# VectorE scales chunks 0 and 1 of a loop directly behind the sums of chunks 2 and 3

## The chip, the cores and the metric

The kernel runs on one core of one Trainium2 chip. The metric is the device time of one execution in microseconds (us), as the median of the runs: 4879.39 us over 3 runs (4878.88 to 4888.92).

The engines named below are PE (TensorE, matrix products; its weight loads are listed as PEld), DVE (VectorE), ACT (ScalarE), POOL (GpSimd) and SP (SyncE, which issues most DMAs).

## The reference, cut to what matters

The reference is a small vision tower on 64 images of 64 x 64 pixels. Its first part, a "tokenizer", is a Fourier neural operator; the other parts (attention, two expert layers, a recurrent layer) are not touched by the change.

```python
h = layer_norm(x @ fc0_w + fc0_b, ln0_g, ln0_b)          # 3 -> 32 channels, per pixel
for i in range(LAYERS):                                  # LAYERS = 4
    x1 = spectral_conv(h, w1, w2)                        # rfft2, mix 24 x 12 modes, irfft2
    x2 = jnp.einsum('bchw,oc->bohw', h, conv_w[i]) + conv_b[i]...
    h = layer_norm(x1 + x2, ln_g[i], ln_b[i])            # over the 32 channels of each pixel
    if i < LAYERS - 1: h = gelu(h)
h = gelu(h @ fc1_w + fc1_b); h = gelu(h @ fc2_w + fc2_b); h = h @ fc3_w + fc3_b
```

All data are fp32. The means of the layer norms are taken out beforehand in the weights, so that on the chip a layer norm is: square, sum over 32 channels, one over the root of it, multiply.

## The kernel before, in words

The tokenizer takes the images in 4 groups of 16 and each group in 2 units (u = 0, 1) of 8 images. For each group it runs 5 stages: the embedding (stage 0), three layers in a loop on the device (stage 1 in the code, l = 0, 1, 2), and the last layer (stage 4). Each stage runs a "main" once for each unit. So there are 4 x 5 x 2 = 40 mains: 8 of the embedding, 24 of layers in the loop, 8 of the last layer. Behind each main but those of the last layer stands a "forward" (the Fourier transform and the mixing of its modes), and behind both mains of the last layer an MLP.

A main works on 16 chunks of 128 partitions x 512 columns, c = 0 to 15. For each chunk:

- PE forms it in one of six PSUM banks (`wide[c % 6]`). In a layer that is the inverse transform (line 454) and the convolution (line 457). Line 454 is issued for an even chunk and the odd chunk behind it together, as a pair, from two halves of the partitions; each half first waits until the bank that it writes has been scaled by VectorE (`main_free`, line 453). So chunk 6 waits for the scale of chunk 0 and chunk 7 for that of chunk 1, and PE takes nothing else until both are issued. In the embedding a chunk is one product (line 447), with the same wait of its own.
- ACT squares it into `sq[c % 2]` (line 730). It waits for the sum of chunk c - 2 (`red_done`).
- DVE sums the squares over 32 channels (line 708, "sum" below).
- One over the root (`rstd`): of chunks 0 and 1, 2 and 3, 6 and 7, 10 and 11, 14 and 15 in nine small DVE operations (`newton_steps`, lines 659 to 676), which run directly behind the sum of chunk 1, 3, 7, 11 and 15. Of chunks 4, 5, 8, 9, 12 and 13 on POOL (lines 762 and 765), behind the sum of that chunk.
- DVE multiplies the chunk by it into `xn[c % 2]` and frees the bank (line 699, `scale`). It waits for `rstd` (`wait_rstd`), and for PE to have read `xn` two chunks before.
- PE transposes `xn` (line 465), five chunks behind the forming of chunks (LAG = 5). ACT applies gain, bias and GELU (line 742). In the layers of the loop PE turns the result once more (line 473) and ACT copies that (line 748).

Each engine takes its instructions in the written order, and semaphores alone join the engines. The order on DVE is that of `dve_main`, lines 704 to 719: a sum, from c = 3 on the scale of chunk c - 3 behind it, then the nine operations where they are due. In the last chunks of a main DVE and ACT also copy what PE forms for the inverse transform of the next main (line 424, line 598). The DMAs of the tokenizer are issued on SP.

The loop on DVE before:

```python
for c in range(NCH):                       # NCH = 16
    dve.wait_ge(sq_full, m + c + 1)
    if c >= 4:
        wait_rstd(dve, m, c - 4)
    dve.tensor_reduce(ssum[:, c % 4, :], ...).then_inc(red_done, 1)   # line 708
    if c >= 3:
        scale(c - 3)                                                   # line 699
    if c % 4 == 3 or c == 1:
        dve_newton(dve, m, c)                                          # lines 659 to 676
```

Of the kernel before, what the change touches and what calls it, by code (L numbers as in the profile page):

```python
# [107 lines left out]
def tokenizer(nc, t, tok, named):  # L108
# [9 lines left out]
    with ctx:  # L118
# [245 lines left out]
        def base_of(g, s, u, l=None):  # L364

            if l is not None:
                return (g * CHUNKS_GROUP + l * (UNITS * NCH) + (START + (UNITS + u) * NCH),
                        g * AX_GROUP + l * AX_LAYER + (START + AX_STAGE0 + u * (AX_LAYER // 2)))
            chunks = g * CHUNKS_GROUP + (START + (s * UNITS + u) * NCH)
            if s == 0:  # L370
                return chunks, g * AX_GROUP + (START + u * (AX_STAGE0 // 2))
            done = AX_STAGE0 + (s - 1) * AX_LAYER
            return chunks, g * AX_GROUP + (START + done + (0 if s == LAYERS else u * (AX_LAYER // 2)))
# [19 lines left out]
        def after(n, c, depth):  # L393

            return n + max(0, c - depth + 1)
# [211 lines left out]
        def drain_inverse(eng, j, g, u, stage, k):  # L607
            n = inv_of(g, u, stage)
            a, e = k // 2, k % 2
            eng.wait_ge(inv_full[j], n + (k // 2 + 1))  # L610
            copy(eng, j, zv[0:112, :, a, :, e, :],
                 aux[j][0:112, :].rearrange("p (i d r) -> p r d i", i=8, d=2)).then_inc(inv_free[j], 1)
# [66 lines left out]
        def dve_newton(dve, m, c):  # L679

            if c == 1:
                newton_steps(dve, m, c, early, m, 2, rstd_done, 4)
            else:
                newton_steps(dve, m, c, newton, (m - START) * NEWTON_OPS + (START + (c // 4) * 4 * NEWTON_OPS), 4, newton, 4)

        def wait_rstd(dve, m, c):

            if c % 4 < 2:
                dve.wait_ge(rstd_done, m + 4 * (c // 4) + 2 * (c % 4 + 1))
            else:  # L690
                dve.wait_ge(newton, (m - START) * NEWTON_OPS + (START + (c // 4 + 1) * 4 * NEWTON_OPS))

        def dve_main(dve, g, s, u, l, nxt):
            m, _ = base_of(g, s, u, l)

            def scale(d):
                wait_rstd(dve, m, d)
                dve.wait_ge(tp_full, after(m, d, 2))
                dve.tensor_tensor(xn[:, d % 2, :].rearrange("p (n c) -> p n c", c=CH),  # L699
                                  wide[d % 6][:, :].rearrange("p (n c) -> p n c", c=CH),  # L700
                                  rstd[:, d % 4, :].unsqueeze(2).to_broadcast([128, 16, CH]),
                                  ALU.mult).then_inc(main_free, 1)

            for c in range(NCH):
                dve.wait_ge(sq_full, m + c + 1)
                if c >= 4:
                    wait_rstd(dve, m, c - 4)
                dve.tensor_reduce(ssum[:, c % 4, :], sq[:, c % 2, :].rearrange("p (n c) -> p n c", c=CH), AX.X,  # L708
                                  ALU.add).then_inc(red_done, 1)
                if c >= 3:  # L710
                    scale(c - 3)
                if c % 4 == 3 or c == 1:
                    dve_newton(dve, m, c)
            for d in range(NCH - 3, NCH):
                scale(d)
                if nxt is not None:
                    drain_inverse(dve, 0, g, *nxt, 2 * (d - NCH + 3))
            if nxt is not None:
                drain_inverse(dve, 0, g, *nxt, 6)
# [114 lines left out]
        with nc.Block() as block:  # L834
# [47 lines left out]
            @block.vector  # L882
            def _(dve):
                dve.memset(xs[:, :], 0.0).then_inc(xs_zero, 1)
                for i, counter in enumerate((*aux_full, *aux_free, *inv_full, *inv_free, *row_full, *row_free, turn_full, turn_free, main_full, main_free, sq_full, red_done, var_done, rstd_done, newton, early,
                                             tp_full, tp_free, fc1_full, g1_done, fc2_full, g2_done)):
                    dve.memset(start[:, i:i + 1], 0.0).then_inc(counter, START)
                dve.wait_ge(xs_zero, 1)
                drains(dve, 0, dve_main, dve_mlp)
# [803 lines left out]
```

## Time and profile before

| what | value |
| --- | --- |
| median of 3 runs | 4879.39 us |
| the profiled execution's own time | 4884.81 us |
| its span (first to last instruction) | 4883.0 us |
| PE busy | 3992.8 us (82%) |
| DVE busy | 2321.4 us (48%) |
| ACT busy | 2100.9 us (43%) |
| POOL busy | 809.0 us (17%) |
| mean granted TensorE clock | 0.909 |

The busy time of an engine is the sum over its instructions. The shares are averages over parts of the kernel with different limits, so a stage has to be read on its own. The granted clock is a share of full speed: 1.00 is the level of 2.4 GHz and 0.50 that of 1.2 GHz.

### The profile page before, as it was taken

How to read it: one execution, taken by the hardware profiler on the slowest of the kernel's cores; microseconds unless marked ns; L12 is line 12 of the kernel's file. 1: busy time of each engine (PE TensorE's matmuls, PEld its weight loads, DVE VectorE, ACT ScalarE, POOL GpSimd, SP SyncE). 2: the span in 40 equal slices, each digit the busy share in tenths (PEclk: the TensorE clock that was granted, in tenths of full speed). 3: DMA queues.
4: the chain of work that ended last, by engine and by line, in shares of the span. 5: the costliest groups of instructions: out<-in, count | busy, mean ns of one | idle time of the engine just before them, and what ended most of it. 6: DMA issues, size and time to landing. Idle time of an engine off the chain costs nothing. (4 is left out here: it accounts for less than half of the span.)

```text
span 4883.0 us, 102255 instructions
## 1 busy us (share of the span) xinstructions
PE 3992.8 (82%) x39344; PEld 3051.8 (62%) x39344; DVE 2321.4 (48%) x5028; ACT 2100.9 (43%) x3178; POOL 809.0 (17%) x540
## 2 busy tenths in 40 slices
PE   0189999996899999868999999699999995867268
PEld 0068788842687878427888783278888732753146
DVE  6554444531544445225444442244445422777666
ACT  1154444465544444654454446544444473221113
POOL 0031221310212112112121221112212210000020
PEclk9989999998899999989999999799999997778679
DMA  9501202200022021000210210002112101000000
GB/s 205 162 22 60 79 21 64 75 1 16 21 71 69 21 76 63 1 16 21 79 60 21 79 60 2 15 21 79 60 28 72 60 2 31 1 1 1 0 1 9
DMA packets 168694, 213.38 MB, mean 44 GB/s; under 512 B 156402, under 2 KB 158679, under 8 KB 159874
## 3 DMA queue, kind: packets, MB, share of 16 engines
q1 hardware_dynamic: 166514, 182.84, 12.8%
q10 hardware_dynamic: 1680, 23.60, 2.0%
q8 instruction: 347, 5.69, 0.5%
q14 instruction: 153, 1.25, 0.1%
HBM read 147.28 MB, written 59.12 MB: 42 GB/s over the span
## 5 line engine op out<-in xcount | busy, mean ns | idle before, releaser
L765 POOL TENSOR_TENSOR rstd<-var,mhalf 128x16 f32<-128x16 f32 x240 | 698.4, 2910 | 38.8 <-POOL var L762 17.1
L742 ACT ACTIVATE h<-tp,gb 128x512 f32<-128x512 f32 x640 | 554.0, 868 | 303.9 <-PE tp L465 301.9
L708 DVE TENSOR_REDUCE ssum<-sq 128x16 f32<-128x512 f32 x640 | 432.6, 683 | 453.7 <-ACT sq L730 451.3
L762 POOL TENSOR_TENSOR var<-ssum,eps 128x16 f32<-128x16 f32 x240 | 52.0, 217 | 3146.9 <-DVE ssum L708 3146.9
L457 PEld LDWEIGHTS main<-convw,h 128*128 128x128 f32 x3072 | 416.1, 213 | 164.8 <-issue 164.8
L465 PE MATMUL tp<-ident,xn 128*128 128x128 f32 x2560 | 438.7, 299 | 85.5 <-DVE xn L699 80.8
L730 ACT ACTIVATE sq<-main 128x512 f32<-128x512 f32 x480 | 286.4, 599 | 464.0 <-PE main L457 417.4
L506 PE MATMUL main<-fwd_w,pix 128*128 128x96 f32 x4096 | 464.8, 276 | 7.0 <-ACT pix L598 7.0
L506 PEld LDWEIGHTS main<-fwd_w,pix 128*128 128x128 f32 x4096 | 459.8, 192 | 10.3 <-DVE pix L598 8.7
L457 PE MATMUL main<-convw,h 128*128 (+1 forms) x3072 | 465.6, 304 | 0.0
L465 PEld LDWEIGHTS tp<-ident,xn 128*128 128x128 f32 x2560 | 324.1, 154 | 179.6 <-DVE xn L699 141.8
L424 PE MATMUL aux<-inv_r,yd 96*48 96x64 f32 x8192 | 420.0, 256 | 7.1 <-DVE zq L598 4.1
L424 PEld LDWEIGHTS aux<-inv_r,yd 96*48 96x48 f32 x8192 | 388.9, 185 | 46.3 <-issue 34.9
L454 PE MATMUL main<-zq,inv_w 48*128 48x512 f32 x768 | 290.1, 684 | 104.9 <-DVE xn L699 65.5
L699 DVE TENSOR_TENSOR xn<-main,rstd 128x512 f32<-128x512 f32 x480 | 326.9, 682 | 9.4 <-PE tp L465 9.4
L598 DVE COPY t_w<-main 128x384 f32<-128x384 f32 (+1 forms) x192 | 94.2, 491 | 473.5 <-PE main L506 392.7
L598 ACT COPY t_w<-main 128x384 f32<-128x384 f32 (+1 forms) x192 | 81.5, 425 | 505.8 <-PE main L506 405.2
L473 PE MATMUL tp<-ident,h 128*128 128x128 f32 x1536 | 240.0, 280 | 0.0
L748 ACT COPY pix<-tp 128x512 f32<-128x512 f32 x384 | 221.3, 576 | 19.2 <-PE tp L473 19.2
L598 DVE COPY zq<-aux 112x512 f32<-112x512 f32 x128 | 88.2, 689 | 265.5 <-PE aux L424 265.5
L573 PE MATMUL main<-h,f1w 32*128 32x512 f32 x1024 | 182.1, 672 | 14.1 <-ACT pix L773 9.6
L539 PE MATMUL main<-xs,mixw 128*64 128x32 f32 x6144 | 188.9, 223 | 0.0
(240 smaller groups left out, 5952.5 us busy)
## 6 DMA issues: line engine op xcount, KB each, us to landing
mixw<-mix_scratch SPq DMA_DIRECT2D x16, 4608.0 KB, 18.0
y_scratch<-t_w SPq DMA_DIRECT2D x256, 144.0 KB
yd<-y_scratch SPq DMA_DIRECT2D x32, 1152.0 KB, 7.3
mix_scratch<-mixw SPq DMA_DIRECT2D x64, 288.0 KB, 4.8
mixw<-mix_scratch ACTq DMA_DIRECT2D x1, 4608.0 KB, 13.8
h<-in_L_tok_w1r ACTq DMA_DIRECT2D x6, 576.0 KB, 9.7
h<-in_L_tok_w1i ACTq DMA_DIRECT2D x6, 576.0 KB, 10.1
h<-in_L_tok_w2r ACTq DMA_DIRECT2D x6, 576.0 KB, 18.6
```

Source lines behind the costliest of these rows:

```text
L424: mm = pe.matmul(aux[j][64 * half:64 * half + 48, 64 * i:64 * i + 64], ydv[:, u, 8 * e + i, :, :, a].rearrange("p s n -> p (s n)"), inv_r[ ...
L454: pe.matmul(wide[(c + half) % 6][:, :], inv_w[rows, :], zq[rows, 256 * c:256 * c + 512], start=True, stop=False)
L457: mm = pe.matmul(bank[:, 128 * i:128 * i + 128], h[:, (u * S + 4 * c + i) * 128:(u * S + 4 * c + i) * 128 + 128], convw[:, layer, :] if l ...
L465: mm = pe.transpose(tp[0 if turns else d % 2][:, 128 * i:128 * i + 128], xn[:, d % 2, 128 * i:128 * i + 128], ident[:, :])
L473: mm = pe.transpose(tp[1][:, 128 * i:128 * i + 128], h[:, (u * S + 4 * d + i) * 128:(u * S + 4 * d + i) * 128 + 128], ident[:, :])
L506: mm = pe.matmul(main[j][:, 48 * i:48 * i + 96], pv[:, c0 + i, 2 * ap:2 * ap + 2, :].rearrange("p a r -> p (a r)"), fwd_w[:, :], start=Tru ...
L598: return eng.tensor_copy(out, in_) if j == 0 else eng.copy(out, in_)
L699: dve.tensor_tensor(xn[:, d % 2, :].rearrange("p (n c) -> p n c", c=CH), wide[d % 6][:, :].rearrange("p (n c) -> p n c", c=CH), rstd[:, d ...
L708: dve.tensor_reduce(ssum[:, c % 4, :], sq[:, c % 2, :].rearrange("p (n c) -> p n c", c=CH), AX.X, ALU.add).then_inc(red_done, 1)
L730: act.activation(sq[:, c % 2, :], wide[c % 6][:, :], ACT.Square, scale=CH ** -0.5 / (CUBIC if c % 4 >= 2 or c < 2 else 1)).then_inc(sq_ful ...
L742: act.activation(out, in_, fn, bias=gb[:, 1, stage:stage + 1] if l is None else gb[:, 1, bass.ds(stage, 1)], scale=gb[:, 0, stage:stage + ...
L765: pool.tensor_tensor(rstd[:, c % 4, :], var[:, c % 4, :], mhalf[:, :], ALU.pow).then_inc(rstd_done, 2)
```

## The change

Behind the sum of chunk 2 stands the scale of chunk 0, and behind the sum of chunk 3 that of chunk 1, ahead of the nine operations for chunks 2 and 3. Behind the sum of chunk 4 there is no scale any more. From chunk 5 on the order is as before. No instruction is added or taken away, and no wait either.

```diff
                 dve.tensor_reduce(ssum[:, c % 4, :], ...
                                   ALU.add).then_inc(red_done, 1)
-                if c >= 3:
+                if c in (2, 3):
+                    scale(c - 2)
+                if c >= 5:
                     scale(c - 3)
                 if c % 4 == 3 or c == 1:
                     dve_newton(dve, m, c)
```

The order on DVE from chunk 2 to chunk 5 ("N" for the nine operations):

```
before: sum 2, sum 3, scale 0, N(2,3), sum 4, scale 1, sum 5, scale 2
after:  sum 2, scale 0, sum 3, scale 1, N(2,3), sum 4, sum 5, scale 2
```

## Rows read from the trace of the kernel before

**Rows 1.** Waits, whole span: engine, line, releaser: us in total, times, longest.
```profile
PE main L454 <- DVE xn L699: 65.5, 36, 2.0
```

**Rows 2.** PE in time, one layer main: start, length, engine, line, operation [idle before].
```profile
1464.75 0.62 PE L465 MATMUL tp<-ident,xn 128*128 128x128 f32 x4
1465.30 1.12 PE L454 MATMUL main<-zq,inv_w 48*128 48x512 f32 x2
1468.43 1.12 PE L454 MATMUL main<-zq,inv_w 48*128 48x512 f32 x2 [2.01 <-DVE xn L699]
...
1474.86 1.13 PE L454 MATMUL main<-zq,inv_w 48*128 48x512 f32 x4
...
1479.64 1.61 PE L454 MATMUL aux<-zq,inv_w 48*128 48x512 f32 x4
```

**Rows 3.** DVE in time, the same main.
```profile
1462.78 1.28 DVE L708 TENSOR_REDUCE ssum<-sq 128x16 f32<-128x512 f32 x2
1463.98 0.68 DVE L699 TENSOR_TENSOR xn<-main,rstd 128x512 f32<-128x512 f32 x1
1464.57 0.17 DVE L659 TENSOR_SCALAR var<-ssum 128x32 f32<-128x32 f32 x1
...
1467.09 0.69 DVE L708 TENSOR_REDUCE ssum<-sq 128x16 f32<-128x512 f32 x1
1467.69 0.68 DVE L699 TENSOR_TENSOR xn<-main,rstd 128x512 f32<-128x512 f32 x1
...
1471.41 0.69 DVE L708 TENSOR_REDUCE ssum<-sq 128x16 f32<-128x512 f32 x1 [1.85 <-ACT sq L730]
...
1475.32 0.68 DVE L699 TENSOR_TENSOR xn<-aux,rstd 128x512 f32<-128x512 f32 x1
...
1479.40 0.68 DVE L699 TENSOR_TENSOR xn<-aux,rstd 128x512 f32<-128x512 f32 x1
...
1502.18 0.69 DVE L699 TENSOR_TENSOR xn<-main,rstd 128x512 f32<-128x512 f32 x1
```

**Rows 4.** POOL in time, the same main.
```profile
1468.36 2.91 POOL L765 TENSOR_TENSOR rstd<-var,mhalf 128x16 f32<-128x16 f32 x1 [0.22 <-POOL var L762]
1471.67 2.91 POOL L765 TENSOR_TENSOR rstd<-var,mhalf 128x16 f32<-128x16 f32 x1 [0.22 <-POOL var L762]
```

**Rows 5.** Stretches: length, busy PE, PEld, DVE, ACT, POOL, granted clock, DMA share, GB/s.
```profile
1466.40:1468.40 2.00, 0.02 (x1) 0.00 (x0) 1.79 (x6) 0.00 (x0) 0.26 (x2) 1.00 1.10 258
1468.40:1474.40 6.00, 5.97 (x31) 5.21 (x32) 2.45 (x4) 2.27 (x4) 5.78 (x3) 0.72 0.14 37
1474.40:1479.60 5.20, 5.20 (x41) 4.15 (x39) 3.69 (x13) 3.95 (x8) 0.18 (x1) 1.00 0.02 5
```

**Rows 6.** DVE in time: first and last of 32 layer mains, and the odd one.
```profile
413.54 0.69 DVE L708 TENSOR_REDUCE ssum<-sq 128x16 f32<-128x512 f32 x1
...
425.45 0.68 DVE L699 TENSOR_TENSOR xn<-aux,rstd 128x512 f32<-128x512 f32 x1
...
448.24 0.69 DVE L699 TENSOR_TENSOR xn<-main,rstd 128x512 f32<-128x512 f32 x1
...
2937.87 0.69 DVE L708 TENSOR_REDUCE ssum<-sq 128x16 f32<-128x512 f32 x1
...
2947.74 0.68 DVE L699 TENSOR_TENSOR xn<-aux,rstd 128x512 f32<-128x512 f32 x1
...
3903.69 0.69 DVE L708 TENSOR_REDUCE ssum<-sq 128x16 f32<-128x512 f32 x1
...
3916.36 0.68 DVE L699 TENSOR_TENSOR xn<-aux,rstd 128x512 f32<-128x512 f32 x1
```

**Rows 7.** DVE in time, one main of the embedding: sum 4, scale 4.
```profile
1292.55 0.69 DVE L708 TENSOR_REDUCE ssum<-sq 128x16 f32<-128x512 f32 x1
...
1297.98 0.68 DVE L699 TENSOR_TENSOR xn<-aux,rstd 128x512 f32<-128x512 f32 x1
```

**Rows 8.** Line 765 alone: count, shortest/median/longest ns, first and last start.
```profile
L765 POOL TENSOR_TENSOR rstd<-var,mhalf x240: 2909/2910/2915, 247.2 to 3929.8; 128x16 f32<-128x16 f32 x120
```

## The prediction

> **What bounds the kernel now.** I read the list of waits first, for where PE, busy for 82% of the span, stands idle for VectorE. One entry sticks out: line 454, the pair of inverse products, waited 65.5 us for the scale in 36 waits, none over 2.0 us [rows 1]. Thirty-two of these belong to the 32 mains of the layers (24 in the loop, 8 in the last layer), one in each, always at the pair of chunks 6 and 7.
>
> I then read one layer main in time, engine by engine. PE issues the first half of that pair at 1465.30, and the second only at 1468.43, because it waits for scale 1 [rows 2]. DVE could have run scale 1 at 1464.57; it ran the nine operations for chunks 2 and 3 there (until 1467.09) and sum 4, and scale 1 started at 1467.69 [rows 3]. From that start to PE's second half are 0.74 us. So PE stands for 2.0 us [rows 5], and besides the halves, which together take 1.13 us at chunks 8 and 9, took 1.12 us each here [rows 2]: some 3.1 us of PE's time are gone.
>
> The third view is the windows by granted clock: 1.00 up to the end of the gap, 0.72 over the 6 us behind it, 1.00 again after that [rows 5]. 0.72 is a mixture of the two levels (1.2 and 2.4 GHz): 56% of 6 us at the low one, which costs about half of that, 1.7 us. The gap is what went before this fall.
>
> Behind chunk 10 the main is rigid. From scale 5 to scale 15 it is 22.78 us in this main [rows 3] and 22.79 us in the first of the loop [rows 6], though the way to scale 5 differs by up to 2 us. All 24 mains of the loop have 22.8 us here, the last layer's two kinds 21.55 and 20.17 us. So I reckon a main's gain by how much earlier scale 5 starts.
>
> **The change part by part.** No instruction, DMA or wait is added, so DVE's busy time stays. Each moved step is counted from the main of rows 2 to 4.
>
> *Scale 0 takes the place of sum 3.* Sum 2 and sum 3 start at 1462.78 and 0.60 us later, scale 0 at 1463.98 [rows 3]. After: scale 0 at 1463.38, sum 3 at 1463.98. The transposes of chunk 0 started at 1464.75, behind PE's own work and not behind scale 0, so nothing is gained here. Sum 3 comes 0.60 us later; its only reader outside DVE is ACT's square of chunk 5, which needs PE to finish chunk 5, at about the time of the transposes (1464.75). That covers it; without this cover it would cost 0.6 us once a main.
>
> *Scale 1 goes ahead of the nine operations.* It starts at 1464.57 in place of 1467.69, and its result reaches PE at 1464.57 + 0.74 = 1465.31, when PE is ready for the pair (1465.30). The two halves run together, 1.13 us, and PE goes on to chunk 6 at about 1466.4 in place of 1469.5: 3.1 us earlier.
>
> *The nine operations and sum 4 come 0.60 us later.* Sum 4 starts at 1467.69 in place of 1467.09. Sum 5 and scale 2 keep their time, since the same work lies ahead of them (1468.29, 1468.88). Queued behind the late sum 4 are ACT's square of chunk 6, which now waits for sum 4 about a microsecond though PE has its chunk ready, and POOL's root for chunk 4. That is the new limit. POOL's operation ended 1468.36 + 2.91 = 1471.27, 4.18 us behind the start of sum 4 [rows 3, 4]. Nothing waited for it before, for scale 4 started at 1475.32, 4.05 us after that. Now sum 6 no longer waits for its square (1.85 us of idle before [rows 3]); sum 6, scale 3 and sum 7 follow close on scale 2, and scale 4 waits for POOL.
>
> *Where scale 5 then comes.* Counted from the old start of sum 4: 0.60 (later) + 4.18 (to POOL's end) + 0.10 (hand-over, an estimate: about half the 0.22 of idle between POOL's own two operations [rows 4]) = 4.88 us to scale 4; 0.60 to the nine operations for chunks 6 and 7; 2.52 for these (1464.57 to 1467.09); 0.60 for sum 8. That is 8.60 us: 1467.09 + 8.60 = 1475.69, where it was 1479.40. Gain 3.71 us. POOL's second operation, for chunk 5, ends 3.31 us behind its first [rows 4], and scale 5 comes 3.72 us behind scale 4, so it isn't late.
>
> *Is PE there in time?* A round of two chunks takes 4.78 us at full clock (1474.86 to 1479.64 [rows 2]). From the pair of chunks 6 and 7 at 1465.30, two rounds lead to 1474.9, with some small waits (scale 3, ACT's copy) to about 1475.8. Scale 5 reaches PE at 1475.69 + 0.74 = 1476.43. So DVE and POOL are last by 0.6 us, and the sum of 8.60 us stands.
>
> The sum over the mains: (scale 5 - sum 4) - 8.60, read for each. The first gives 11.91 - 8.60 = 3.31, the last 12.67 - 8.60 = 4.07 [rows 6]. The 12 mains of u = 0 in the loop have 3.31 to 4.97 (49.9 together), the 12 of u = 1 have 3.66 to 5.19 (47.3), the last layer's 8 have 30.2. One of those gains only 9.87 - 8.60 = 1.27 [rows 6]: there the clock did not fall behind the gap. Together 127.3 us.
>
> *The embedding.* Here DVE and a PE at the low clock share the bound. Scale 4 came 5.43 us behind sum 4 [rows 7]; after, POOL allows 4.88. So at most 0.55 us a main, 8 mains, 4.6 us. From below it is nothing, if ACT's square of chunk 7 comes no earlier.
>
> Sum: 127.3 + 4.6 = 131.9 us, from 4884.81 us of the profiled execution to 4752.9. The median of the runs shown is 5.4 us below that execution, which gives 4747.5. I take 4750 us.
>
> *Bounds.* For PE's clock: at best it stays up behind a gap that is gone, as the sum supposes. At worst it falls as before. Then PE keeps only the 3.1 us, and 0.5 us more where the pair of chunks 10 and 11 (1.61 us, against 1.13) no longer waits: 3.6 us a main at most, and those below 3.6 as reckoned. That is 111 + 4.6 = 116 us, 4763 on the median. From above, some 10 us more if POOL's hand-over is nothing and the embedding gains more. An extra loss of 1 us a main (DVE behind POOL, say) would be 32 us.
>
> *A rule that speaks against it.* POOL's line 765 took between 2909 and 2915 ns in all 240 cases [rows 8], many of them beside DVE's nine operations. The Trainium skill (GPSIMD Engine Reference, "1. Specifications") says that GpSimd shares its SBUF interface with VectorE and that they contend when a VectorE instruction has two SBUF inputs. Now POOL's root for chunk 5 moves beside the nine operations for chunks 6 and 7, of which several are of that kind; by that rule it would be stretched. No stretching shows in those 240, so the sum has none of it.
>
> **The rivals.**
>
> *The clock falls nevertheless* (the bound above): 4763 us. For it: PE still has small waits in this stretch, and in the embedding it runs at the low clock for long stretches. Against it: the gap of 2.0 us stood ahead of the fall, and it goes.
>
> *POOL stretched by DVE:* the nine operations take 2.52 us; if POOL stood still for a quarter of that, 0.6 to 0.7 us, in each of 32 mains, about 22 us of the gain would go: 4770 us. It decides only where scale 5 waits for chunk 5's root, whose margin is 3.72 - 3.31 = 0.41 us. That is the rule above; the evenness of rows 8 speaks against it.
>
> *The gain is taken back later in the main or in the forward:* 4879 us. For it: PE waits in other places as well. Against it: the rigid stretch behind scale 5, and the yd transfer, the only one that the end of a main needs; it is issued early in a main, lands within 7.3 us (median, from the table of DMA issues), and is wanted only behind chunk 15, near the main's end (1502.18 [rows 3]).
>
> *Slower: the later sum 4 sets the end.* If scale 4 hung on POOL's root already, or the squares on the sums, the 0.60 us that sums 3 and 4 are later would come out in all 40 mains: 24 us, 4903 us. It decides from the point where scale 4 has no slack behind POOL. Against it: the slack was 4.05 us here and 5.43 - 4.28 = 1.15 us in the embedding, both above 0.60.
>
> **How the numbers follow.** Forecast, 4750: 0.65. Clock falls or POOL is stretched, 4763 to 4770: 0.25. Taken back, 4879: 0.05. Slower, 4903: 0.05. The range is 4733 to 4795: below, the 10 us more and the 5 us between profile and median; above, the rivals that only shrink the gain and most of the 32 us. A measurement of this kernel can tell about 0.2%, 10 us, from no change. Faster by more than that 0.91, within it 0.04, slower 0.05.
>
> **What would show it.** In the profile after: no 2 us wait of line 454 at chunks 6 and 7, and both halves in one entry of 1.13 us; granted clock 1.00 behind them; DVE idle ahead of scale 4 with POOL's line 765 as releaser; scale 5 8.6 us behind the old place of sum 4, hence 8.0 us behind its new one; 22.8 us from scale 5 to scale 15 as before. The prediction is wrong if the clock still falls behind chunk 6, if scale 5 comes later than 8.6 us, or if the stretch behind it grows by what was gained.

## The result, and the profile after

The changed kernel takes 4753.6 us (median of 4 runs, 4752.02 to 4757.54), the kernel before 4881.36 us beside it. The ratio is 0.9737, with a 95% interval of 0.972 to 0.9754: faster by 2.6%, 128 us. The forecast was 4750 us, range 4733 to 4795. The span went from 4883.0 to 4751.1 us, by 131.9 us, and the mean granted clock from 0.909 to 0.927. DVE's busy time is the same (2321.4 and 2320.5 us), as is the number of instructions.

The same main as in rows 2 to 5 (second group, first pass of the loop, u = 1) after the change. Lines behind 710 are two higher now. First PE in time [answers to rows 2]:

```profile
1424.94 0.60 PE L465 MATMUL tp<-ident,xn 128*128 128x128 f32 x4
1425.47 1.15 PE L454 MATMUL main<-zq,inv_w 48*128 48x512 f32 x4
1426.55 1.16 PE L457 MATMUL main<-convw,h 128*128 x8
...
1430.06 0.63 PE L465 MATMUL tp<-ident,xn 128*128 128x128 f32 x4 [0.59 <-ACT h L744]
...
1431.06 1.13 PE L454 MATMUL main<-zq,inv_w 48*128 48x512 f32 x4
...
1435.85 2.18 PE L454 MATMUL aux<-zq,inv_w 48*128 48x512 f32 x4
```

Both halves of chunks 6 and 7 stand in one entry of 1.15 us; before there were two of 1.12 with 2.01 us of waiting between. From that pair to the pair of chunks 10 and 11 it is now 10.38 us (1435.85 - 1425.47), where it was 14.34 (1479.64 - 1465.30). The last pair lasts 2.18 us, where it lasted 1.61 before and two halves that run together take 1.13: its second half waits for scale 5. DVE [rows 3] and POOL [rows 4] show why:

```profile
1423.57 0.68 DVE L699 TENSOR_TENSOR xn<-main,rstd 128x512 f32<-128x512 f32 x1
1424.16 0.68 DVE L708 TENSOR_REDUCE ssum<-sq 128x16 f32<-128x512 f32 x1
1424.76 0.68 DVE L699 TENSOR_TENSOR xn<-main,rstd 128x512 f32<-128x512 f32 x1
1425.35 0.17 DVE L659 TENSOR_SCALAR var<-ssum 128x32 f32<-128x32 f32 x1
...
1427.87 1.28 DVE L708 TENSOR_REDUCE ssum<-sq 128x16 f32<-128x512 f32 x2
1429.07 0.68 DVE L699 TENSOR_TENSOR xn<-main,rstd 128x512 f32<-128x512 f32 x1
...
1432.08 0.69 DVE L699 TENSOR_TENSOR xn<-aux,rstd 128x512 f32<-128x512 f32 x1 [0.47 <-POOL rstd L767]
...
1436.17 0.68 DVE L699 TENSOR_TENSOR xn<-aux,rstd 128x512 f32<-128x512 f32 x1
```

```profile
1429.14 2.91 POOL L767 TENSOR_TENSOR rstd<-var,mhalf 128x16 f32<-128x16 f32 x1 [0.22 <-POOL var L764]
1432.45 2.91 POOL L767 TENSOR_TENSOR rstd<-var,mhalf 128x16 f32<-128x16 f32 x1 [0.22 <-POOL var L764]
```

POOL's root for chunk 4 ends at 1429.14 + 2.91 = 1432.05, and scale 4 starts 0.03 us behind it, after 0.47 us of idle. The list of waits says how often that is so (releaser, us in total, times, longest):

```profile
PEld main L454 <- DVE xn L699: 20.4, 65, 1.4
PE main L454 <- DVE xn L699: 2.0, 5, 0.6
DVE xn L699 <- POOL rstd L767: 20.3, 40, 0.6
```

DVE waits for POOL in 40 of 40 mains; before it never did. PE's wait of rows 1 fell from 65.5 us in 36 waits to 2.0 us in 5.

For the clock I read one stretch in each of the 32 layer mains: from 9 to 18 us behind the main's first sum. In the kernel before the granted clock lies below 0.97 in 31 of them (mean 0.728; about 0.62 in 15 of them, 0.81 in 16), in the changed kernel in 1 (mean 0.994). The columns are those of rows 5. Two mains of the kernel before, then one of the changed kernel:

```profile
1380.66:1389.66 9.00, 8.48 (x36) 6.90 (x38) 3.70 (x7) 3.23 (x6) 6.22 (x4) 0.62 1.03 408
1467.61:1476.61 9.00, 8.18 (x44) 6.50 (x45) 4.92 (x11) 3.73 (x6) 6.22 (x4) 0.81 0.20 46
```

```profile
1427.79:1436.79 9.00, 8.41 (x62) 6.50 (x60) 7.34 (x20) 6.89 (x12) 6.49 (x6) 1.00 0.29 71
```

### The profile page after: what moved, and what is told of

It reads as the page before. It is cut to its first block and busy times, and to the rows that moved or that the text cites. A ratio compares the mean times of both kernels' runs of the same rounds, so it can differ in the third digit from the quotient of the medians.

```text
span 4751.1 us, 102255 instructions
## 1 busy us (share of the span) xinstructions
PE 3905.3 (82%) x39344; PEld 2988.4 (63%) x39344; DVE 2320.5 (49%) x5028; ACT 2089.2 (44%) x3178; POOL 809.0 (17%) x540
## 5 line engine op out<-in xcount | busy, mean ns | idle before, releaser
L465 PE MATMUL tp<-ident,xn 128*128 128x128 f32 x2560 | 418.3, 289 | 102.5 <-DVE xn L699 86.2
L457 PEld LDWEIGHTS main<-convw,h 128*128 128x128 f32 x3072 | 381.2, 197 | 151.8 <-issue 151.8
L457 PE MATMUL main<-convw,h 128*128 (+1 forms) x3072 | 428.9, 288 | 0.0
L465 PEld LDWEIGHTS tp<-ident,xn 128*128 128x128 f32 x2560 | 304.7, 147 | 196.4 <-DVE xn L699 169.0
L454 PE MATMUL main<-zq,inv_w 48*128 48x512 f32 x768 | 249.7, 662 | 40.7 <-issue 38.5
```

The costliest lines, as they stand in the source:

```text
L454: pe.matmul(wide[(c + half) % 6][:, :], inv_w[rows, :], zq[rows, 256 * c:256 * c + 512], start=True, stop=False)
L457: mm = pe.matmul(bank[:, 128 * i:128 * i + 128], h[:, (u * S + 4 * c + i) * 128:(u * S + 4 * c + i) * 128 + 128], convw[:, layer, :] if l ...
L465: mm = pe.transpose(tp[0 if turns else d % 2][:, 128 * i:128 * i + 128], xn[:, d % 2, 128 * i:128 * i + 128], ident[:, :])
```

## The experiments

All were timed beside the kernel before, whose median was 4881 to 4883 us in them.

**Which of the two moves.** Two kernels make one move each.

```diff
 scale0_only:                          scale1_only:
+                if c == 2:            +                if c == 3:
+                    scale(0)          +                    scale(0)
+                if c >= 4:            +                    scale(1)
+                    scale(c - 3)      +                if c >= 5:
                                       +                    scale(c - 3)
```

> Only scale 0 moves (behind sum 2); scale 1 stays behind sum 4. Theory (the gain comes from scale 1, for which PE holds back the pair of chunks 6 and 7): scale 1 starts where it did before, the 2.0 us gap and the fall of the clock stay, and the time is that of the kernel before, 4881 us within 6. Rival (scale 0 frees the transposes of chunk 0 and with them the rest): about half of the 128 us or more, 4817 or less.

> Only scale 1 moves: sum 2, sum 3, scale 0, scale 1, nine operations, sum 4, sum 5, scale 2. Theory: scale 1, sum 4 and POOL's roots come at the same times as in the changed kernel, so the time is the same, 4754 us within 5, though PE's transposes of chunk 0 wait 0.6 us longer in some mains. Rival (both moves are needed): 4780 to 4820.

scale0_only took 4891.52 us, ratio 1.0015 [1.0006, 1.0024]: 8 us slower than the kernel before, a little outside the 6 expected. scale1_only took 4755.86 us, 0.9742 [0.9728, 0.9755]: that of the changed kernel. So scale 1 brings all of it, and scale 0's move nothing. For the 8 us the trace shows a candidate. In scale0_only the nine operations stand directly behind the sum that they read (in the kernel before, scale 0 stands between):

```profile
1467.75 0.68 DVE L708 TENSOR_REDUCE ssum<-sq 128x16 f32<-128x512 f32 x1
1468.54 0.18 DVE L659 TENSOR_SCALAR var<-ssum 128x32 f32<-128x32 f32 x1
```

They start 0.79 us behind it. Behind a scale they start 0.59 us after that (1424.76 to 1425.35 above). Sum 4 and scale 1 are 0.20 us later for it in all 40 mains. But the 8 us are not 40 times 0.2 us: from the first sum to scale 15 the loop's 24 mains are 0.5 us longer each, those of the embedding and of the last layer are not longer, and the clock falls in all 32 layer mains (mean 0.712 over the stretch above). How much of the 8 us is the late start and how much the clock isn't shown.

**How much is the gap, how much the clock.** In scale1_behind_nine scale 1 comes 0.47 us earlier than before, while sum 4 and POOL are about as late as in the changed kernel (0.14 us later, as the nine operations stand directly behind sum 3 here too).

```diff
                 if c % 4 == 3 or c == 1:
                     dve_newton(dve, m, c)
+                if c == 3:
+                    scale(1)
```

> As the changed kernel, but scale 1 stands behind the nine operations for chunks 2 and 3 and ahead of sum 4, so POOL's work is as late as in the changed kernel and PE's gap is 1.4 us in place of 2.0. If the fall of the clock is what most of the loss came from and any gap brings it: 4754 + 32 x about 2.7 = 4840 us. If the shorter gap no longer lets the clock fall: PE's pair ends 2.5 us later than in the changed kernel, 1.0 us of PE's waits there go, and 0.8 us a main is left: 4754 + 27 = 4780 us.

It took 4856.7 us, 0.9942 [0.9929, 0.9956], beyond the upper of the two values. PE's wait in the main looked at is 1.56 us, and the clock still falls in 31 of 32 mains (mean 0.762):

```profile
1454.00 1.12 PE L454 MATMUL main<-zq,inv_w 48*128 48x512 f32 x2
1456.67 1.12 PE L454 MATMUL main<-zq,inv_w 48*128 48x512 f32 x2 [1.56 <-DVE xn L699]
1457.73 1.84 PE L457 MATMUL main<-convw,h 128*128 x8
```

The convolution of chunk 6 took 1.84 us where it takes 1.16 at full clock. The gap became shorter in 20 mains only (1.56 to 1.79 us in those of u = 1 and of the last layer; the clock fell in 19 of them). In the loop's mains of u = 0 it is 1.61 to 2.14 us, for there the first half starts earlier, behind the earlier scale 0. The second half starts 0.46 to 0.47 us earlier in all 32, and with the clock still falling 27 us of the 128 are saved.

In gap_filled the old order of DVE stays, and PE repeats the product of the first half twice before the real one, in the same bank:

```diff
                                 pe.wait_ge(main_free, after(m, c + half, 6))
+                                if c == 6 and half == 0:
+                                    for _ in range(2):
+                                        pe.matmul(wide[0][:, :], inv_w[rows, :], zq[rows, 256 * c:256 * c + 512],
+                                                  start=True, stop=True, skip_group_check=True)
```

> The kernel before in its old order of VectorE, with the product of the first half (chunk 6) issued two more times into its own bank, ahead of the real one, so that PE computes 2.2 us more in each of 32 mains and is not idle while it waits for scale 1. Theory (the fall of the clock comes from PE's standing still): the second half starts when it did, the clock stays at 1.00 behind it, about 1.7 us a main come back in the mains with a short fall and up to 3.5 in those with a long one, and PE's waits behind the pair are the same: 4883 - 32 x 2.2 = about 4813 us, faster by doing more. Rival (the fall has another cause, or comes from the kind of work that goes before): 4883 us or a little more.

It took 4854.92 us, 0.9944 [0.9931, 0.9958]: faster by doing more, but by 27 us in place of 70. The same stretch as above shows the clock down in 22 of 32 mains (mean 0.804), in the main shown too, although PE waited only 0.29 us (in no main more than 0.3):

```profile
1454.15 1.98 PE L456 MATMUL main<-zq,inv_w 48*128 48x512 f32 x4
1455.97 1.02 PE L458 MATMUL main<-zq,inv_w 48*128 48x512 f32 x2
1457.29 1.84 PE L458 MATMUL main<-zq,inv_w 48*128 48x512 f32 x2 [0.29 <-DVE xn L703]
1459.06 2.07 PE L461 MATMUL main<-convw,h 128*128 x8
```

So PE need not stand still for the clock to fall. A further kernel fills the same gap with the convolution's products, which use all 128 rows of the array:

```diff
+                                if c == 6 and half == 0:
+                                    for i in range(8):
+                                        pe.matmul(wide[0][:, 128 * (i % 4):...], h[:, ...], convw[...],
+                                                  start=True, stop=True, skip_group_check=True)
```

> As gap_filled (old order of VectorE, extra work for PE where it would wait for scale 1), but the extra work is eight 128-column products of the convolution, which use all 128 rows of the array, in place of two products of 48 rows. PE's extra time is the same, some 2.1 us a main, and the results are overwritten. If the clock falls because PE does nothing but one half's 48-row products and waiting for too long, and not because of the wait alone: no main of the layers falls any more (gap_filled: 22 of 32, the kernel before: 31 of 32), 2.2 us a main come back, 4882 - 70 = 4812 us. If what fills the gap doesn't matter: as gap_filled, 4855 us.

It took 4797.38 us, 0.9826 [0.9812, 0.9839]: 84 us less than the kernel before, with DVE's order untouched, and the clock at 1.00 in all 32 mains:

```profile
1440.43 1.95 PE L456 MATMUL main<-convw,h 128*128 x16
1442.31 1.12 PE L458 MATMUL main<-zq,inv_w 48*128 48x512 f32 x2
1443.65 1.12 PE L458 MATMUL main<-zq,inv_w 48*128 48x512 f32 x2 [0.22 <-DVE xn L703]
1444.70 1.16 PE L461 MATMUL main<-convw,h 128*128 x8
```

The two fillings take PE about the same time (1.98 and 1.95 us) and leave about the same wait; they differ in what PE computes. The second half starts as late as before, so what was saved came with the clock: from first sum to scale 15 the 40 mains are 72 us shorter (129 in the changed kernel), and 13 us more lie between the mains, where the mean granted clock was a little higher too (0.948 against 0.942); why isn't shown. The rest came only when PE's work on chunk 6 started earlier. That the wait alone, or the lone halves alone, bring the fall is not shown by these two.

**The pair.** In halves_unpaired the order of DVE is the old one, but PE issues each half of chunks 6 and 7 with its own chunk.

```diff
-                        if c % 2 == 0:
-                            for half in range(2):
+                        if c % 2 == 0 or c == 7:
+                            for half in ((0,) if c == 6 else (1,) if c == 7 else range(2)):
```

> The kernel before in its old order of VectorE, but PE issues the two halves of chunks 6 and 7 one by one, each with its chunk's convolution: chunk 6 no longer stands behind scale 1. Theory: PE forms chunk 6 in what was the gap (1.1 us of work), still waits about 0.9 us for scale 1 at the transposes of chunk 1, and pays 1.1 us for a half that runs alone. Without a fall of the clock 2.6 us a main go, 4883 - 83 = 4800 us; with a fall behind the shorter wait, 4845 us. Rival (it isn't the pair that holds PE back): 4883 us.

It took 4790.94 us, 0.9812 [0.9798, 0.9826]: 91 us less, and the clock at 1.00 in all 32 mains, though PE waits 0.92 us for scale 1 a little later:

```profile
1438.27 1.12 PE L455 MATMUL main<-zq,inv_w 48*128 48x512 f32 x2
1439.33 1.16 PE L458 MATMUL main<-convw,h 128*128 x8
1441.41 0.66 PE L466 MATMUL tp<-ident,xn 128*128 128x128 f32 x4 [0.92 <-DVE xn L700]
```

So it is the pair that turned a late scale into a standing PE: chunk 6 needed nothing from scale 1.

**What is last now.** The next two move sum 4, and with it POOL's root for chunk 4, to either side.

```
changed:               sum 2, scale 0, sum 3, scale 1, N(2,3), sum 4, sum 5, scale 2
scale2_ahead_of_sum4:  sum 2, scale 0, sum 3, scale 1, N(2,3), scale 2, sum 4, sum 5
sum4_ahead_of_nine:    sum 2, scale 0, sum 3, scale 1, sum 4, N(2,3), sum 5, scale 2
sums4and5_ahead:       sum 2, scale 0, sum 3, scale 1, sum 4, sum 5, N(2,3), scale 2
```

> As the changed kernel, but scale 2 stands ahead of sum 4, so that sum 4 and POOL's root for chunk 4 come another 0.6 us later, and scale 2 comes 1.2 us earlier. Theory (POOL's root sets scale 4): scale 4 and scale 5 come 0.6 us later in each of 40 mains, 24 us: 4778 us. Rival (POOL's wait only fills slack, the transposes of chunk 2 that ask for scale 2 set the time): 4754 us or less.

> As the changed kernel, but sum 4 stands ahead of the nine operations for chunks 2 and 3, so POOL's root for chunk 4 ends 2.5 us earlier. Theory (POOL's root sets scale 4, and behind it the nine operations and scale 5 set PE's pair of chunks 10 and 11): scale 4 comes 0.6 us earlier in every main, then stands behind sum 7, and 32 x 0.63 + 8 x 0.3 = 22 us go: 4731 us. Rival (PE or ACT sets the time from chunk 6 on, POOL's wait only fills slack): 4754 us within 4.

> As sum4_ahead_of_nine, but sum 5 stands ahead of the nine operations too. Theory (with sum 4 early, POOL is no longer last, and DVE's own order from chunk 6 on and PE are): the same work lies ahead of scale 2, so nothing moves behind it: 4725 us within 4. Rival (POOL's second root, for chunk 5, or ACT's square of chunk 7 is last): it goes on falling, 4715 us or less.

scale2_ahead_of_sum4 took 4781.87 us (0.9795 [0.9781, 0.9808]): 28 us more than the changed kernel, 24 expected. sum4_ahead_of_nine took 4725.12 us (0.9675 [0.9662, 0.9689]): 28 us less, 22 expected. In the latter DVE no longer waits for POOL; scale 4 starts right behind sum 7:

```profile
1420.91 0.68 DVE L708 TENSOR_REDUCE ssum<-sq 128x16 f32<-128x512 f32 x1
1421.50 0.68 DVE L699 TENSOR_TENSOR xn<-aux,rstd 128x512 f32<-128x512 f32 x1
```

POOL's root set scale 4 in the changed kernel: with sum 4 0.66 us later, scale 4 comes 0.65 us later in every main of the loop, and those mains are 0.65 us longer; with sum 4 2.5 us earlier, scale 4 comes 0.68 us earlier, up to where sum 7 stops it, and they are 0.68 us shorter. sums4and5_ahead took 4728.51 us (0.9679 [0.9665, 0.9693]), the same as sum4_ahead_of_nine within the intervals, as expected. Both beat the changed kernel by some 0.6%.

**Slack on PE.** The changed kernel with the extra products of gap_filled:

> The changed kernel with the same two extra 48-row products ahead of the pair of chunks 6 and 7 as in gap_filled. PE never waits there, it only does 2.1 us more of half-array work. If the clock falls only where PE waits: PE is 2.1 us later, of which 1.0 us vanishes in the wait for scale 5: 4754 + 32 x 1.1 = 4789 us, clock 1.00 in all 32 mains. If a stretch of lone halves is enough: the clock falls in a good part of the mains and another 1.5 to 2 us are lost in each: 4815 to 4850 us.

It took 4754.73 us (0.974 [0.9727, 0.9753]), neither of the two values: the extra work costs nothing that the time shows. In the main looked at, chunk 6's convolution came 1.69 us later than in the changed kernel (1430.26, main's first sum at 1420.81, against 1426.55 and 1418.79), and the clock stayed at 1.00 in all 32 mains. Part of the extra work ran beside the second half, as there is no wait between any more:

```profile
1427.49 1.55 PE L456 MATMUL main<-zq,inv_w 48*128 48x512 f32 x3
1428.45 0.69 PE L458 MATMUL main<-zq,inv_w 48*128 48x512 f32 x1
1428.88 0.59 PE L456 MATMUL main<-zq,inv_w 48*128 48x512 f32 x1
1428.99 1.34 PE L458 MATMUL main<-zq,inv_w 48*128 48x512 f32 x3
1430.26 1.16 PE L461 MATMUL main<-convw,h 128*128 x8
```

For the clock it says little, since the stretch of lone halves became shorter than in gap_filled. For the limit it says much: of the 1.69 us, only 0.35 come out at scale 4 in the loop's mains of u = 1 (as the one shown). So PE has some 1.3 us to spare there between chunks 6 and 10 of the changed kernel. The loop's 24 mains are 4.6 us longer together, and the last layer's 4.2 us shorter, most of it because two of them had a fall of the clock behind scale 5 in the changed kernel.

## Why the prediction was right, and which terms were off

**The mechanism held at each step.** Scale 1 now reaches PE when PE is ready for the pair (in the loop's mains of u = 0 up to 0.6 us after the first half); scale 4 waits for POOL in every main; the stretch from scale 5 to scale 15 is what it was (22.79 us in all 24 mains of the loop). Read for each main from its first sum to scale 15, the 40 mains are 129.0 us shorter: 50.6 us in the loop's mains of u = 0 (49.9 forecast), 43.7 in those of u = 1 (47.3), 26.9 in the last layer (30.2), 7.8 in the embedding (4.6). The other 2.9 us of the span lie outside the mains. That the span fell by 131.9 us, the very sum of the forecast, is luck: 3.6 and 3.3 us too little in two terms stand against 0.7 and 3.2 too much in two others and these 2.9.

**Scale 5 behind sum 4.** The forecast was 8.0 us behind the new place of sum 4. The mains of u = 0 in the loop have 7.94; the main shown has 8.30 (1427.87 to 1436.17), and all 12 of u = 1 lie between 8.28 and 8.31. Counted from the old place of sum 4 that is 8.9 us: one of the prediction's own signs of being wrong (scale 5 later than 8.6 us) came in these 12. There the nine operations contain a pause of 0.46 us where others have 0.1. Rows 3 show it before the change as well: from scale 4 to scale 5 they have 4.08 us, and I had reckoned 3.72 from an undisturbed set. That is 0.3 us in the 12 mains of u = 1, most of their 3.6 us. What makes the pause isn't shown.

**The last layer.** In two of its eight mains the stretch behind scale 5 grew by 1.6 us (20.17 to 21.76, 21.55 to 23.15), with the granted clock below 1.00 in it (0.87 and 0.93 over these stretches). In a third it shrank by 0.46 us. So "rigid" held in 29 of 32 layer mains.

**The embedding** gained 1.0 us a main and not 0.55: the step from sum 4 to scale 4 came out (0.6 us), and some more came behind it: in the group's second embedding main (u = 1, first group), for one, a wait of 1.02 us of sum 15 for its square is gone.

**The clock was under-sized.** The prediction took 1.7 us a main from one window of 0.72. The main chosen had the milder of two sizes of fall (0.81 over the 9 us; 0.62 in about half of the mains). The mean over all 32 mains of the kernel before is 0.728 over 9 us, which is 9 x 0.272 = 2.4 us of full-speed time. scale1_behind_nine, where the clock falls in 31 mains, took 4857 us, where the reckoning without a fall gave 4780. The sum was still right, since it was counted from how late scale 5 had come in each main, and that has the fall in it. Whether the rival "the clock falls nevertheless", at 4763 us (16 us of the gain), was too cheap as well isn't shown: no run has the fall in all mains without the late pair, and PE's time to spare would hide a part of it. In the one main of the changed kernel where the clock falls in that stretch (0.81), it cost nothing: with 36.96 us from first sum to scale 15 this main is the shortest of the four of its kind.

**What the fall comes from.** "The gap is what went before this fall" was true of the trace, but the fall need not stand directly behind the gap. In 7 mains it begins within it; in the main of rows 5 PE first worked for 2 us at the full clock (columns as there):

```profile
1468.40:1470.40 2.00, 1.97 (x10) 1.21 (x11) 1.16 (x2) 0.00 (x0) 2.00 (x1) 1.00 0.43 111
1470.40:1472.40 2.00, 2.00 (x12) 2.00 (x11) 0.99 (x2) 1.28 (x2) 1.78 (x3) 0.50 0.00 0
```

And gap_filled shows that the fall comes without the gap too: with PE at work on lone halves and hardly waiting, the clock fell in 22 mains. The Trainium skill (TensorE: Matmul & The Clock Gate, "HAM oscillation — how this bites in real kernels") puts the falls of its example down to waits of PE between bursts of products. Here the clock fell behind a wait of 2.0 us in 31 of 32 mains; filling the wait kept it up in 9 of these 31 with half-array products, and in all 31 with products over the whole array. What PE has to do to keep the clock is open.

**The rivals.** Slower (late sums): the 0.6 us are there, as scale2_ahead_of_sum4 shows by adding as many again, but before the change they had slack. Taken back later: not so, by the stretches behind scale 5 above. POOL stretched by DVE: line 767 took 2909 to 2916 ns in all 240 cases, as in rows 8, now with DVE's nine operations for chunks 6 and 7 beside its root for chunk 5:

```profile
L767 POOL TENSOR_TENSOR rstd<-var,mhalf x240: 2909/2910/2916, 247.3 to 3799.3; 128x16 f32<-128x16 f32 x120
```

The contention of which the Trainium skill (GPSIMD Engine Reference, "1. Specifications") speaks does not show in this kernel's operations; the nine operations took 2.52 us beside that root too (mains of u = 0), as before.

## What to carry to other kernels

Where a main or loop has a rigid tail, count a change by how much earlier the tail's first instruction starts in each pass: that holds the waits and the clock together, and needs no price for either, as long as neither stays behind the change (the clock stayed up in 31 of 32 mains here). An engine that takes its work in order stops at the first wait; if two pieces are issued as a pair, the piece that is ready stands behind the one that isn't, so give the pair's later input first place on the engine that makes it, or issue the pieces apart (91 us here). And when a wait goes, look at what was moved back to make room: here sum 4, whose reader on POOL became last, and moving it ahead as well was worth another 28 us.

## What the runs showed of the hardware that I had not expected

- PE's granted clock fell to 1.2 GHz behind some 3 us of lone 48-row products with waits of at most 0.3 us, in 22 of 32 mains, and in none where 128-row products filled the same time: 4855 against 4797 us.
- A small DVE operation that waits for the sum directly ahead of it starts 0.79 us after that sum's start (scale0_only); with a scale in between, 0.59 us behind the scale. It is not the sum as such: in sum4_ahead_of_nine the nine operations stand directly behind sum 4, which they don't read, and start 0.59 us behind it. So the result of a sum costs 0.2 us more when it is wanted at once.

```profile
1415.46 0.68 DVE L708 TENSOR_REDUCE ssum<-sq 128x16 f32<-128x512 f32 x1
1416.05 0.17 DVE L659 TENSOR_SCALAR var<-ssum 128x32 f32<-128x32 f32 x1
```

- Two more products of 48 rows in each of 32 mains (chunk 6 is 1.7 us later by them in the main shown) changed the time by nothing that can be told (4754.73 against 4753.6 us).
